# Attention of the last layer: scores and value mix as three split products, with the order of the batch's work moved

### What does this kernel compute?

```python
# layer 2 (per batch): two-layer perceptron with shared and per-batch expert columns
h = gelu(x @ W1 + b1)                                    # 256 -> 1024
x = x + concat([h @ W2 + b2, h @ We[idx] + be[idx]])     # 192 + 64 columns
# layer 3 (per batch): attention against a given side input
q = x + braak_embed[stage][..., None]
attn = softmax(einsum('bsd,btd->bst', q, key))
x = x + einsum('bst,btd->bsd', attn, key)                # key is also the value
```

### What was edited?

Query, key, value and transposed probabilities get a high and a low part (fp32r). ScalarE copies the high parts; VectorE subtracts for query and probabilities, GpSimd for key and value. Scores and mix become 12 split products each. On TensorE the scores move from before to after output round 0, the transposes from before to after output round 2, and the mix of batch n - 1 from the end of the body to the body of the next batch, ahead of its output round 0. The other engines' orders follow.

```diff
+        def product(out, w, x):
+            for m in range(C):
+                for k in range(C):
+                    for i, j in ((0, 0), (1, 0), (0, 1)):
+                        ins = pe.matmul(out[:, m], w[i][:, k, m * P:m * P + P], x[j][:, k],
+                                        start=(k == 0 and i == j == 0), stop=(k == C - 1 and j == 1))
...
+            pe.wait_ge(qlo_done, n + 1)
+            pe.wait_ge(load_lo, 3 * n + KEY)
+            product(pS, query_p, key_p[par]).then_inc(s_mm, 1)
...
         def body(n, par, ahead, splits, has_3):      # TensorE
             if ahead:
                 hidden(n + 1, 1 - par, 0)
+            if not first_two(n):
+                mix_values(n - 2, par)
+            output(n, par, 0)
             if has_3:
                 scores(n - 1, 1 - par)
-            output(n, par, 0)
             if ahead:
                 hidden(n + 1, 1 - par, 1)
             output(n, par, 1)
             if ahead:
                 hidden(n + 1, 1 - par, 2)
+            output(n, par, 2)
             if has_3:
                 turn(n - 1)
-            output(n, par, 2)
             if ahead:
                 hidden(n + 1, 1 - par, 3)
             output(n, par, 3)
-            if has_3:
-                mix_values(n - 1, 1 - par)
...
         def body(n, par, ahead, splits, has_3):      # VectorE
             if has_3:
-                maxima(n - 1)
+                split(n, 3)
+                low_query(n - 1)
             if ahead:
                 split(n + 1, 0)
+            if not first_two(n):
+                final(n - 2, par)
             if has_3:
+                maxima(n - 1)
                 normalize(n - 1)
             if ahead:
                 split(n + 1, 1)
-                split(n + 1, 2)
             if splits:
                 low_x(n + 2, par)
+            if ahead:
+                split(n + 1, 2)
+            if has_3:
+                low_prob(n - 1)
             residual(n, par)
             queries(n, par)
-            if ahead:
-                split(n + 1, 3)
-            if has_3:
-                final(n - 1, 1 - par)
...
         def body(n, par, ahead, splits, has_3):      # ScalarE
+            if has_3:
+                high_query(n - 1)
             if ahead:
                 hidden(n + 1, 0)
+            high_value(n, par)
             if has_3:
                 exps(n - 1)
             if ahead:
                 hidden(n + 1, 1)
+                high_key(n + 1, 1 - par)
+                expert_high(n + 1, 1 - par)
                 hidden(n + 1, 2)
             if has_3:
                 turned(n - 1)
             if splits:
                 high_x(n + 2, par)
             if ahead:
-                expert_high(n + 1, 1 - par)
                 hidden(n + 1, 3)
...
         def body(n, par, ahead, splits, has_3):      # GpSimd
+            low_value(n, par)
+            if not first_two(n):
+                store(n - 2, par)
             if ahead:
+                low_key(n + 1, 1 - par)
                 expert_low(n + 1, 1 - par)
-            if has_3:
-                store(n - 1, 1 - par)
```

More of the change, by code:

```diff
@@ L1495, in expert_and_final @@
     hid_lo = [sb(f"hid_lo{i}", [P, 2, S], F32R) for i in range(ROUNDS)]
+    key_p = [[sb(f"key_{part}{i}", [P, C, S], F32R) for part in ("hi", "lo")] for i in range(2)]
+    value_p = [[sb(f"value_{part}{i}", [P, C, D], F32R) for part in ("hi", "lo")] for i in range(2)]
     query = sb("query", [P, C, S])
+    query_p = [sb(f"query_{part}", [P, C, S], F32R) for part in ("hi", "lo")]
     neg_max = sb("neg_max", [P, C])
@@ L1500, in expert_and_final @@
     prob = sb("prob", [P, C, S])
-    prob_t = sb("prob_t", [P, C, S])
+    prob_t = [sb(f"prob_t_{part}", [P, C, S], F32R) for part in ("hi", "lo")]
     y = [sb(f"y{i}", [P, C, S]) for i in range(2)]
@@ L1509, in expert_and_final @@
                                                   for n in ("d_exp", "d_bias", "d_emb", "d_key", "d_val", "stored"))
-    d_w1, d_b1, d_w2, w_hi, w_lo = (sem(n) for n in ("d_w1", "d_b1", "d_w2", "w_hi", "w_lo"))
-    xhi_done, xlo_done, ehi_done, elo_done = (sem(n) for n in ("xhi", "xlo", "ehi", "elo"))
+    d_w1, d_w2, w_hi, w_lo = (sem(n) for n in ("d_w1", "d_w2", "w_hi", "w_lo"))
+    xhi_done, xlo_done, load_hi, load_lo = (sem(n) for n in ("xhi", "xlo", "load_hi", "load_lo"))
     hid_mm, gelu_done, hhi_done, hlo_done, out_mm, x3_done = (sem(n) for n in ("hid_mm", "gelu", "hhi", "hlo", "out_mm", "x3"))
     query_done, s_mm, max_done, exp_done, inv_done, prob_done = (sem(n) for n in ("query", "s_mm", "max", "exp", "inv", "prob"))
-    t_mm, pt_done, v_mm, y_done = (sem(n) for n in ("t_mm", "pt", "v_mm", "y"))
+    t_mm, pthi_done, ptlo_done, v_mm, y_done = (sem(n) for n in ("t_mm", "pthi", "ptlo", "v_mm", "y"))
+    qhi_done, qlo_done = sem("qhi"), sem("qlo")
     def xn(n, k):
@@ L1524, in batch_of, with first_two @@
         return src[bass.ds(n, 1)]
-    LOADS = 7
+    LOADS = 8
+    KEY, EXPERT, VALUE = 1, 2, 3
     block = ctx.enter_context(nc.Block())
+    def first_two(n):
+        return isinstance(n, int) and n < 2
     def loop(eng, body):
@@ L1542, in _ @@
         sp.dma_start(w1[:], t["w1"].rearrange("(k p) e -> p k e", p=P)).then_inc(d_w1, 16)
-        sp.dma_start(b1[:], t["b1"]).then_inc(d_b1, 16)
+        sp.dma_start(b1[:], t["b1"]).then_inc(d_in, 16)
         sp.dma_start(w2[:], t["w2"].rearrange("(k p) e -> p k e", p=P)).then_inc(d_w2, 16)
@@ L1557, in load @@
             if not (isinstance(n, int) and n < 2):
-                sp.wait_ge(elo_done, n - 1)
+                sp.wait_ge(load_lo, 3 * (n - 2) + EXPERT)
             sp.dma_start(we[par][:], t["we"][bass.ds(expert, 1)].rearrange("o p k e -> p (o k) e")).then_inc(d_exp[par], 16)
@@ L1567, in load @@
             if not (isinstance(n, int) and n < 2):
-                sp.wait_ge(s_mm, n - 1)
+                sp.wait_ge(load_lo, 3 * (n - 2) + KEY)
             src = batch_of(t["keyT"], n)
@@ L1572, in load @@
             if not (isinstance(n, int) and n < 2):
-                sp.wait_ge(v_mm, n - 1)
+                sp.wait_ge(load_lo, 3 * (n - 2) + VALUE)
             src = batch_of(t["key"], n)
@@ L1593, in expert_low, with low_key, low_value @@
         def expert_low(n, par):
-            pool.wait_ge(ehi_done, n + 1)
+            pool.wait_ge(load_hi, 3 * n + EXPERT)
             pool.tensor_tensor(w2b_lo[par][:, :, SHARED - P:P], we[par][:], w2b_hi[par][:, :, SHARED - P:P].bitcast(F32),
-                               ALU.subtract).then_inc(elo_done, 1)
+                               ALU.subtract).then_inc(load_lo, 1)
+        def low_key(n, par):
+            pool.wait_ge(load_hi, 3 * n + KEY)
+            pool.tensor_tensor(key_p[par][1][:], key_t[par][:], key_p[par][0][:].bitcast(F32), ALU.subtract).then_inc(load_lo, 1)
+        def low_value(n, par):
+            pool.wait_ge(load_hi, 3 * n + VALUE)
+            pool.tensor_tensor(value_p[par][1][:], value[par][:], value_p[par][0][:].bitcast(F32), ALU.subtract).then_inc(load_lo, 1)
         def body(n, par, ahead, splits, has_3):
+            low_value(n, par)
+            if not first_two(n):
+                store(n - 2, par)
             if ahead:
+                low_key(n + 1, 1 - par)
                 expert_low(n + 1, 1 - par)
-            if has_3:
-                store(n - 1, 1 - par)
+        low_key(0, 0)
         expert_low(0, 0)
         loop(pool, body)
+        store(NB - 2, 0)
         store(NB - 1, 1)
@@ L1635, in queries @@
             dve.wait_ge(d_emb[par], landed(n, par))
-            at_least(dve, s_mm, n)
+            at_least(dve, qlo_done, n)
             at = slice(n * S, n * S + S) if isinstance(n, int) else bass.ds(n * S, S)
@@ L1639, in queries, with low_query, low_prob @@
                .then_inc(query_done, 1)
+        def low_query(n):
+            dve.wait_ge(qhi_done, n + 1)
+            at_least(dve, s_mm, n)
+            dve.tensor_tensor(query_p[1][:], query[:], query_p[0][:].bitcast(F32), ALU.subtract).then_inc(qlo_done, 1)
+        def low_prob(n):
+            dve.wait_ge(pthi_done, n + 1)
+            at_least(dve, v_mm, n)
+            dve.tensor_tensor(prob_t[1][:], pT[:], prob_t[0][:].bitcast(F32), ALU.subtract).then_inc(ptlo_done, 1)
         def maxima(n):
@@ L1693, in _ @@
         loop(dve, body)
+        low_query(NB - 1)
+        final(NB - 2, 0)
         maxima(NB - 1)
         normalize(NB - 1)
+        low_prob(NB - 1)
         final(NB - 1, 1)
@@ L1709, in expert_high @@
                 act.wait_ge(out_mm, ROUNDS * (n - 1))
-            act.activation(w2b_hi[par][:, :, SHARED - P:P], we[par][:], ACT.Copy).then_inc(ehi_done, 1)
+            act.activation(w2b_hi[par][:, :, SHARED - P:P], we[par][:], ACT.Copy).then_inc(load_hi, 1)
         def hidden(n, r):
@@ L1730, in turned, with high_key, high_value, high_query @@
             at_least(act, v_mm, n)
-            act.activation(prob_t[:], pT[:], ACT.Copy).then_inc(pt_done, 1)
```

(44 more changed lines are left out.)

### What did one profiled run look like?

How to read it: one execution, slowest core, us unless ns; L and a number is a source line. 1 busy time by engine, 2 the same in 40 slices (tenths; PEclk the granted TensorE clock), 3 DMA queues, 4 the chain that set the end, 5 groups by cost and what they waited for, 6 DMA issues and landing times. The chain is left out here.

```text
span 2025.2 us, 42780 instructions
## 1 busy us (share of the span) xinstructions
PE 1897.5 (94%) x14030; PEld 1434.2 (71%) x14030; DVE 1491.4 (74%) x2206; ACT 1189.4 (59%) x2458; POOL 699.3 (35%) x719
## 2 busy tenths in 40 slices
PE   6999999999999998289999999999949999999998
PEld 4455555555555554178888888888849999999997
DVE  6788888878888887387878778778736666666664
ACT  1566666666666665246666666666644555555553
POOL 3244444544444444343343433433301111111111
PEclk8899999999999998599999999999969999999998
DMA  4455655655555553100000000000012222222231
GB/s 81 92 110 111 111 108 105 108 101 110 108 110 111 106 106 65 39 1 1 0 0 0 0 0 0 0 0 0 0 52 74 77 87 70 75 88 70 71 92 45
DMA packets 108700, 125.76 MB, mean 62 GB/s; under 512 B 31216, under 2 KB 73200, under 8 KB 108656
## 3 DMA queue, kind: packets, MB, share of 16 engines
q1 hardware_dynamic: 92272, 102.09, 24.3%
q0 software_dynamic: 15360, 22.58, 4.3%
q10 hardware_dynamic: 1024, 0.53, 0.1%
HBM read 56.41 MB, written 9.44 MB: 33 GB/s over the span
## 5 line engine op out<-in xcount | busy, mean ns | idle before, releaser
L394 DVE TENSOR_REDUCE a_top<-a_s 128x4 f32<-128x1024 f32 x256 | 310.1, 1212 | 129.0 <-PE a_s L631 128.6
L494 ACT ACTIVATE a_e<-a_t 128x512 f32<-128x512 f32 x512 | 277.7, 596 | 133.6 <-PE a_t L645 131.7
L404 DVE SCALAR_TENSOR_TENSOR a_e<-a_e,a_w_t 128x1024 f32<-128x1024 f32 x256 | 331.1, 1294 | 6.1 <-ACT a_e L494 6.1
L1717 ACT ACTIVATE c_hid<-c_pH,c_b 128x256 f32<-128x256 f32 x256 | 107.4, 471 | 187.9 <-PE c_pH L1780 187.4
L910 POOL TENSOR_TENSOR b_decayed<-b_table,b_mod_t 128x1024 f32<-128x1024 f32 x64 | 118.8, 1876 | 210.8 <-ACT b_mod_t L1182 203.5
L1341 PE MATMUL b_pS<-b_gated_t,b_decayed 128*128 128x256 f32 x768 | 183.8, 390 | 1.0
L627 PE MATMUL a_s<-a_add_m,ident_bf 128*128 128x512 bf16 x512 | 159.0, 393 | 10.4 <-POOL a_add_m L229 5.5
L660 PE MATMUL a_v<-a_e,a_v_pad 128*32 128x256 f32 x2048 | 165.2, 395 | 1.8 <-ACT a_raw L515 1.1
L1780 PE MATMUL c_pH<-c_x_hi,c_w_hi 128*128 128x256 f32 x512 | 150.3, 294 | 12.4 <-DVE c_w_lo L1682 12.2
L1341 PEld LDWEIGHTS b_pS<-b_gated_t,b_decayed 128*128 128x128 f32 x768 | 142.7, 192 | 23.5 <-issue 6.6
L631 PEld LDWEIGHTS a_s<-a_st 48*128 48x128 f32 x1024 | 78.3, 189 | 112.3 <-issue 112.3
(11 more groups left out here) (253 smaller groups left out, 5194.2 us busy)
## 6 DMA issues: line engine op xcount, KB each, us to landing
a_st<-a_split SPq DMA_DIRECT2D x768, 64.0 KB, 2.5
a_xs<-in_xT SPq DMA_DIRECT2D x32, 256.0 KB, 2.8
x_all<-in_xT SPq DMA_DIRECT2D x32, 256.0 KB, 2.8
a_r_rep<-a_r_rows POOLq DMA_DIRECT2D x32, 256.0 KB, 5.1
c_we<-in_we SPq DMA_DIRECT2D x32, 256.0 KB, 2.7
c_key_t<-in_keyT SPq DMA_DIRECT2D x32, 256.0 KB, 3.2
c_value<-in_key SPq DMA_DIRECT2D x32, 256.0 KB, 2.7
out<-c_y POOLq DMA_DIRECT2D x32, 256.0 KB, 3.2
```

What stands on the lines that cost most here:

```text
L394: dve.tensor_reduce(top[:, qc, half].rearrange("p (r j c) -> p r j c", r=2, j=2)[:, :, cc], ps_s[g % 2][:], AX.X, ALU.max)\
L404: dve.scalar_tensor_tensor(out=buf[:], in0=buf[:], scalar=BIG, in1=w_t[par][:, kc].unsqueeze(1).to_broadcast([P, 4, S]), op0=ALU.min, op1= ...
L494: act.activation(e[g % E_BUFS][:, 2 * r:2 * r + 2], ps_t[r][:], ACT.Exp).then_inc(exp_done, 1)
L1717: ins = act.activation(hid[r % 2][:, i], pH[r][:, i], ACT.Gelu, bias=b1[:, 2 * r + i:2 * r + i + 1])
```

### How long did it take before?

| | before |
|---|---|
| median of 3 runs | 2030.63 us (2028.49 to 2030.67) |
| profiled execution, its time | 2027.18 us |
| its span | 2025.2 us |
| TensorE busy, whole span | 1897.5 us, 94% |
| VectorE / ScalarE / GpSimd busy | 74% / 59% / 35% |
| 1700 to 1750 us: TensorE, VectorE, ScalarE, GpSimd busy | 50.00, 30.55, 27.74, 7.28 us of 50 |

### Faster or slower?

The kernel now needs 0.72% more time.

The changed kernel takes 2044.2 us (median of 5, 2041.07 to 2049.96) against 2030.63 before: ratio 1.0072, 95% interval 1.005 to 1.0094. It is slower, and by less than half of what was forecast. The profiled execution took 2042.56 us, its span 2040.8.

What follows compares the result with a forecast made beforehand. TensorE was taken to bound the last layer before, VectorE's order of work after the change. 2031 + 25 + 4 + 3 = 2063 us, range 2018 to 2090; faster 0.18, same 0.06, slower 0.76.

Steps and rivals of the forecast that it cites:

- TensorE bound before, and the products save 0.6 us a batch (20 us): Last layer: TensorE busy without a gap at 15.3 us a batch; split scores and mix save 20 us if it stays fed.
- TensorE no longer stays fed, because VectorE's order of work comes last: VectorE's order of work becomes the wait that ends last; TensorE wants the next x at about 9.0 us, ready near 10.1.
- the predicted chain: Scores to scores: ScalarE's copy of the next x, its subtraction, then VectorE's queued work and the scores; 16.5 us, 16.1 on average.
- The term of 25 us: Batches of 16.1 us on average from scores to scores, against 15.3 before, cost about 25 us over 31 batches.
- The term of 4 us: GpSimd's third subtraction, of the value, may hold back a VectorE split ahead of the maxima: 4 us in all.
- The longer end, 3 us: Last batch: query and probabilities must be copied and subtracted, a longer chain that adds 3 us.
- The other side, 2014 us if the waits overlapped: ScalarE and GpSimd waits overlap better, TensorE has no gaps, 20 us less 3 come through: 2014 us; any faster result 0.18.

### Why the direction was right and the size wrong

The forecast was 2063 us, 32 above the kernel before; measured were 2044.2, 13.6 above.

The main cause of the slowdown is one GpSimd instruction per batch, the subtraction for the value's low part. It runs just when VectorE wants to subtract in the split that stands ahead of the maxima (a split is the cast and the subtraction that give the high and the low part of one round of the hidden layer). That subtraction then takes 1.67 us instead of 0.69, and maxima, exponentials, gelu and the next x are late in turn. With that GpSimd instruction cut to 8 of 256 columns the kernel took 2020.8 us; with it whole but held until the maxima were done, 2018.5 us; as changed, 2044.2.

- **TensorE bound before, and the products save 0.6 us a batch (20 us): right by the batch.** With all four new subtractions cut to 8 columns TensorE was busy without a gap and a batch took 14.73 us against 15.29, 0.56 less. In total it came to 14.7 us (2014.5 against 2029.2).
- **TensorE no longer stays fed, because VectorE's order of work comes last: right that it is not fed, mostly wrong in why.** A batch took 15.77 us, 1.04 above that floor, and TensorE waited at three places, before the hidden block of the next x, before the mix and before the scores. But with the value's subtraction out of the way, and VectorE's order of work as it was, a batch took 14.90, only 0.17 above the floor. The second half of the predicted chain, from the residual to the low part of the query, was hardly on the path: with both of VectorE's new subtractions cut to 8 columns only 0.26 us a batch came back (2035.2 us). There TensorE's own three blocks from the next x to the end of output round 0 take just as long.
- **The term of 25 us, a chain of 16.1 us a batch: this is the step that failed.** The part from the next x to the end of the scores was predicted at 6.4 us (1.1 + 0.65 + 2.6 + 0.65 + 1.4) and took 6.5 (1711.73 to 1718.25). The part ahead of it, from the end of the scores to the next x's low part, was predicted at 10.1 us, or 9.3 in half of the batches, and took 9.2 (1702.51 to 1711.73 us), of which about 0.7 is the late start of the maxima (1.1 us after the scores, where 0.4 was the rule before). Without that it is 8.5: from the start of the maxima to the end of the subtraction of x it is 8.1 us, here (1703.63 to 1711.73) as in the run with the value's subtraction behind the maxima (1708.38 to 1716.50). That run needed 14.90 us a batch, less than the 15.29 before. In the forecast's terms 31 batches at 14.90 - 15.29 are about 12 us below the kernel before, where the forecast had 25 above.
- **The term of 4 us, GpSimd's third subtraction ahead of the maxima: the right mechanism, sized six times too small.** It cost 0.86 us a batch, 22 to 23 us (2044.2 against 2020.8).
- **The longer end, 3 us: too much.** From the last residual to the last output sum it is 12.45 us (2021.69 to 2034.14) against 11.56 before (2006.97 to 2018.53), 0.9 more.
- **The other side, 2014 us if the waits overlapped:** that is what the kernel reaches with the four subtractions cut (2014.5). With all of them whole and one moved it reached 2018.5.

With the measured terms the sum is 2031 - 12 + 23 + 1 = 2043 us, against 2044.2. That the kernel came out slower was therefore owed to the term put at 4 us and not to the one of 25 on which the forecast rested: without that collision the kernel is faster than before (2018.5 against 2028.1). To that extent the direction was luck.

The predicted chain was too long mainly because of the table of the exponential. ScalarE's copy of the next x was expected to end 8.5 us behind the scores; it ended 7.8 behind them (1702.51 to 1710.30), 7.1 without the late start of the maxima. In the kernel before, ScalarE loads that table in half of the batches only when the maxima are done. The timeline of the kernel before, VectorE's maxima, the table load and the first exponential:

```profile
1711.54 0.69 DVE L1643 TENSOR_REDUCE c_neg_max<-c_pS 128x2 f32<-128x512 f32 x1 [1.50 <-PE c_pS L1804]
...
1712.38 1.28 ACT L1725 ACT_TABLE_LOAD   x1 [1.65 <-DVE c_neg_max L1643]
...
1713.68 0.47 ACT L1725 ACTIVATE c_prob<-c_pS,c_neg_max 128x256 f32<-128x256 f32 x1
```

From the start of the maxima to that of the exponentials it is 2.14 us. In the changed kernel the table is loaded ahead in both halves of the loop (at 1701.11 us, with 1.95 us of waiting behind it), and 0.71 us pass (1703.63 to 1704.34). That is 1.43 us less in every batch, where the forecast had taken off 0.8 in every other one: 1.0 us too much on average. Why the load comes ahead of the wait in one copy of the code and behind it in another stays open. GpSimd's pair of subtractions for key and expert also takes 1.82 + 1.29 us and not twice 1.7.

What GpSimd's subtractions for key and expert cost by themselves was not measured alone; with the value's subtraction moved, 0.17 us a batch above TensorE's floor is left for them and all else. Two more runs bound the explanation. The new order of the bodies alone, with float32 products, took 2026.45 us against 2028.1 (ratio interval 0.9979 to 1.0006), so the order by itself is not the cause. With ScalarE's copy of the next x moved ahead of the exponentials, and the value's subtraction where it was, the kernel still took 2039.8 us: VectorE's subtraction for x then met GpSimd's for the key (1.78 us), and the cast behind it met the one for the expert (1.51 us instead of 0.43).

How the two engines hold each other is plain in the durations. VectorE's subtraction of x took 0.69 us when GpSimd was idle (with all four new subtractions cut), and its end follows GpSimd's by 0.54 us when it was not (1711.73 against 1711.19). The Trainium skill, "SBUF — State Buffer", section "Who interferes with whom", states that a Vector instruction with two SBUF inputs and a GpSimd instruction that reads SBUF exclude each other, and that whichever issues first blocks the other fully. The trace agrees: the split's subtraction, which came 0.27 us after GpSimd's, was lengthened by 0.98 us, while GpSimd's for the key, begun 0.03 us after VectorE's, took 1.82 us instead of 1.29. The same section counts a cast among the instructions that can contend, when it runs in a mode that uses both of VectorE's ports; the cast of 1.51 us agrees that it can be held.

### What carries over to other kernels?

When work goes to GpSimd because it has idle time, look up what VectorE does at the instants when it will run: in these runs the cost was VectorE's next subtraction or cast, lengthened by about what was left of GpSimd's instruction, and it counts in full only where others wait for it. Such work belongs into a stretch where VectorE itself waits, here behind the maxima: one added wait of GpSimd, for the maxima, turned a slowdown of 0.7% into a gain of 0.4%. And in a chain of many links, size each from the state that it will be in: a table load that is late today may hide tomorrow.

### What did the runs show of the hardware?

- A GpSimd subtraction of 128x512 takes 1.29 us when nothing holds it; the 1.70 us of every such instruction before fit a wait of 0.4 us for a VectorE subtraction that had begun just ahead of it (1704.27 against 1704.41 us). Timeline of the kernel before:

```profile
1704.27 0.69 DVE L1623 TENSOR_TENSOR c_hid_lo<-c_hid,c_hid_hi 128x512 fp32r<-128x512 f32 x1
...
1704.41 1.70 POOL L1595 TENSOR_TENSOR c_w2b_lo<-c_we,c_w2b_hi 128x512 fp32r<-128x512 f32 x1 [8.18 <-ACT c_w2b_hi L1710]
```

- The same code, unrolled twice in a loop, had the exponential's table load ahead of the wait for the maxima in one copy and behind it in the other: in the kernel before the exponentials began 2.14 us after the start of the maxima in one (1711.54 to 1713.68) and 0.72 in the other (1726.83 to 1727.55), in the changed one 0.71 in both.
- A scale by a per-partition factor on VectorE, two instructions of 0.62 us together, grew to 0.81 us (start 1710.46) while GpSimd ended its subtraction (1710.52) and issued the output's store (from 1710.45, 0.73 us); which of the two held them is not shown.
